# Attention of a macaron block, queries on partitions with one combined weight matrix, and the expert combine and its norm taken in batch by batch

## The chip, the cores and the metric

One Trainium2 chip, one of its cores. The metric is the device time of one execution in microseconds. Engines are called TensorE (PE in the profile, PEld for its weight loads), VectorE (DVE), ScalarE (ACT), GpSimd (POOL) and sp (SP, which here only issues DMAs).

## The reference, cut to what matters

The input has 8 batches of 1024 tokens of 128 numbers. An expert layer (top 2 of 8), an attention layer and the expert layer again are each added to `x`; each reads a layer norm of it.

```python
def attention(x):                                     # x is the layer norm Y of the stream
    xn = rms(x) * w_in
    # router: p_medium, p_full from the mean of xn; ssm_out: ema of xn along the tokens
    a1 = softmax(q1 @ k1.T * sc); a2 = softmax(q2 @ k2.T * sc)      # 1024 x 1024 per batch
    ctx = (a1 - slr_lam * a2) @ v                     # v has 32 columns
    mixed = ssm_out + (p_medium + p_full) * (ctx @ slr_wo)
    # last token: + p_full * (attention over 64 landmarks)
    out = x + rms(concat([mixed, xn]) @ mix_w) * w_out
    # + 0.1 * a chain of three small products of the mean of out ("bus")
    return out
x = x + 0.5 * experts(layernorm(x)); x = x + attention(layernorm(x)); x = x + 0.5 * experts(layernorm(x))
```

## The kernel before

`program` runs `moe_phase` (first), `attention_constants`, `norm_phase`, `attention_phase` and `moe_phase` (second) one after the other, each a block with a program written out by hand for each engine and semaphores between them. Engines take their instructions strictly in the order in which these programs write them.

**End of the first expert stage.** The rows of the experts have been scattered to `ytok` in HBM, two rows a token. `sp_both` reads both rows of eight token tiles (512 KB each) back, `pool_both` adds them (L585), `dve_both` adds them to `X` (L590) and takes the statistics of the layer norm (`bn_stats` L594, `bn_aggr` L598). `norm_phase` then makes `rstd` and `rmsin` of all 64 tiles at once.

**Attention.** Batch b is in its turn of 16 units while batch b+1 is prepared between the units. Preparation: `act_y` (L1233) makes Y, `act_xn` (L1240) xn; `pe_xT` (L1102) turns it; ScalarE evicts it as `xnT` (L1189, with an accumulator for the router) and rounded as `xnTh` (L1193); `dve_xTl` takes the rest. `pe_proj` (L1113 to L1115) makes Q and K of both softmaxes in three matmuls, `act_proj` (L1199) and `dve_proj` (L1259) evict them. `pe_v_r1` makes V (L1120), the column sum of Y (L1126) and the first products of the router; `dve_r1`, `dve_r2`, `dve_r3` are the router's chain, `dve_ema` the scan (L1274).

The logits are computed twice. `pe_p1` (L1165) has queries on partitions; `dve_p1` (L1334) takes the maximum over 512 keys, 32 of them a batch; the row maxima are turned (`pe_row`, L1181) and put as a 97th row into Q. `pe_st` (L1348) computes the logits again with keys on partitions, two tiles of keys by 512 queries a unit; `act_ex` (L1356) takes the exponential of 128x1024 with no bias, and `pe_pv` (L1365) multiplies by V and a column of ones straight from there, in float32 (two records a call). `dve_ct` evicts, `pe_mix` (L1383) multiplies by the output weights, and per tile `dve_mix` (L1398 to L1405) divides by the sums and adds `base` (L1144, L1145, L1150). `act_sq` (L1388), `dve_ms`, `pool_rr` (a power on GpSimd, L1414) and `dve_o2` (L1419) norm the output; `pe_bus` and `dve_bus` are the small chain; `pool_x`, `dve_x` write `X` and its statistics.

Batches 2 to 5 run in a loop of the engines (`Fori`), so tiles of `X` are addressed by a register there, and short copies (`yscale`, `ybus`, `mv`) stand between.

Of the kernel before, what the change touches and what calls it, by code (L numbers as in the profile page):

```python
# [13 lines left out]
P = 128  # L14
# [48 lines left out]
def moe_phase(nc, tag, persist, M, ins, first):  # L63
# [11 lines left out]
    with ExitStack() as ctx:  # L75
# [73 lines left out]
        st_done, out_done = sem("st_done"), sem("out_done")  # L149
# [438 lines left out]
        def dve_both(dve, k):  # L588
            dve.wait_ge(yy_done, k + 1)
            nc.vector.tensor_tensor(x_of(k), x_of(k), both(k)[:, 0, :, :], ALU.add).then_inc(x_done, 1)  # L590
            if first:
                dve.wait_ge(x_done, k + 1)
                for t in range(8 * k, 8 * k + 8):
                    i = nc.vector.bn_stats(bst[:, t, :], X[:, t, :])  # L594
                i.then_inc(st_done, 1)
                dve.wait_ge(st_done, k + 1)
                for t in range(8 * k, 8 * k + 8):
                    nc.vector.bn_aggr(stats[:, t, :], bst[:, t, :])  # L598
# [45 lines left out]
        def _(sp):  # L644
# [127 lines left out]
        def _(dve):  # L772
# [50 lines left out]
            for k in range(pieces):  # L823
                dve_both(dve, k)

        @block.gpsimd
        def _(pool):
# [25 lines left out]
            for k in range(pieces):  # L853
                pool_both(pool, k)


def norm_phase(nc, tag, persist, T, inner):

    stats, rstd = persist["stats"], persist["rstd"]
    TILES = T // P
    with ExitStack() as ctx:
        v = ctx.enter_context(nc.sbuf_tensor(tag + "v", [P, TILES], F32))
        r = ctx.enter_context(nc.sbuf_tensor(tag + "r", [P, TILES], F32))
        q = ctx.enter_context(nc.sbuf_tensor(tag + "q", [P, TILES], F32))
        link = ctx.enter_context(nc.semaphore(tag + "link"))
        block = ctx.enter_context(nc.Block(tag + "norm"))  # L870
        LINKS = 6

        @block.scalar
        def _(act):
            for n in range(2 if inner else 1):
                act.wait_ge(link, n * LINKS + 1)
                nc.scalar.activation(r[:, :], v[:, :], ACT.Sqrt).then_inc(link, 1)

        @block.vector
        def _(dve):  # L880
            def root(n, out):
                dve.wait_ge(link, n * LINKS + 2)
# [12 lines left out]
            nc.vector.tensor_scalar(v[:, :], stats[:, :, 1], LN_EPS, None, ALU.add).then_inc(link, 1)
# [86 lines left out]
def attention_phase(nc, persist, T, BATCH):  # L982

# [793 lines left out]
```

## Time and profile before

| what | us |
|---|---|
| median of 3 runs | 1876.76 (1875.77 to 1889.45) |
| the profiled execution | 1876.12 |
| its span | 1874.2 |
| TensorE busy in the span | 1488.1 (79%) |
| VectorE, ScalarE, GpSimd busy | 1156.9, 849.7, 663.6 |
| granted TensorE clock, mean | 0.895 of full speed |

A row of "windows" gives for a stretch (start and end in us from the span's start) its length, each engine's busy time with the number of its instructions in brackets, the granted TensorE clock (1.00 is 2.4 GHz, 0.50 is 1.2 GHz), the DMA share and GB/s. A row of "groups" gives line, engine, operation, output and inputs with partitions x elements and the count, then busy time in all, the mean of one in ns, and the engine's idle time before them with what ended it. A row of "instructions in order of time" gives start, duration, engine, line, what it writes and reads, its count, and in brackets the idle time before it and its releaser.

### The profile page before, as it was taken

The page shows a single profiled execution, that of the slowest core. Times are in us where ns is not written, and L with a number is a line of the kernel's source. Part 1 is how long each engine was busy: PE and PEld are TensorE (multiplying, and loading weights), DVE is VectorE, ACT ScalarE, POOL GpSimd, SP SyncE. Part 2 cuts the span into 40 slices and gives each one's busy share as a digit, 9 for nine tenths or more (in the row PEclk, how much of TensorE's full clock was granted, in tenths as well). Part 3 has the DMA queues.
Part 4 walks back from the last instruction along what each step waited for, and adds up shares of the span by engine and source line. Part 5 has one row for each costly group of instructions (what it writes and reads, how often), then busy time and mean ns, then how long its engine had stood idle before and what let it go on. Part 6 is the DMA issues. An engine that isn't in the chain of part 4 may idle for free. (4 is left out here: it accounts for less than half of the span.)

```text
span 1874.2 us, 22502 instructions
## 1 busy us (share of the span) xinstructions
PE 1488.1 (79%) x6168; PEld 975.0 (52%) x6168; DVE 1156.9 (62%) x3200; ACT 849.7 (45%) x1751; POOL 663.6 (35%) x630
## 2 busy tenths in 40 slices
PE   2269998999902799999999999996319999899960
PEld 2257776777701444444544444442317777777750
DVE  7768886566554545666566666644637887566632
ACT  2236666676603145443434444231105666667640
POOL 2756777444450000101010000001273777644443
PEclk9999999999956589998988989897559999999985
DMA  9756766766370000000000000000027766766629
GB/s 303 277 202 200 221 226 217 257 220 221 127 193 18 1 0 1 1 1 1 1 1 1 0 0 1 1 1 1 23 81 250 221 210 211 257 220 220 222 81 264
DMA packets 109414, 231.96 MB, mean 124 GB/s; under 512 B 15792, under 2 KB 65776, under 8 KB 98288
## 3 DMA queue, kind: packets, MB, share of 16 engines
q1 hardware_dynamic: 90032, 192.85, 32.3%
q0 software_dynamic: 18176, 37.52, 5.6%
q8 instruction: 45, 0.74, 0.2%
q14 instruction: 73, 0.60, 0.1%
q10 hardware_dynamic: 1088, 0.25, 0.1%
HBM read 171.51 MB, written 59.06 MB: 123 GB/s over the span
## 5 line engine op out<-in xcount | busy, mean ns | idle before, releaser
L563 POOL DMA_INDIRECT ytok<-ffn_ysb,ffn_rowid x312 | 312.0, 1000 | 322.6 <-ACT ffn_ysb L310 243.6
L508 DVE TENSOR_TENSOR ffn_hl<-ffn_h,ffn_hh 128x512 fp32r<-128x512 f32 x312 | 216.2, 693 | 166.1 <-ACT ffn_hh L296 164.0
L557 POOL DMA_INDIRECT xsort<-ffn_xnd,ffn_sidx x256 | 258.8, 1011 | 137.7 <-issue 77.1
L296 ACT ACTIVATE ffn_hh<-ffn_h 128x512 fp32r<-128x512 f32 x312 | 197.2, 632 | 227.8 <-DVE ffn_h L503 226.8
L1365 PE MATMUL at_psC<-at_Ex,a_V 128*33 128x512 f32 x512 | 266.1, 646 | 0.5 <-ACT at_Ex L1356 0.5
L503 DVE TENSOR_TENSOR ffn_h<-ffn_rg,ffn_psU 128x512 f32<-128x512 f32 x312 | 213.0, 683 | 70.8 <-PE ffn_psU L174 55.1
L289 ACT ACTIVATE ffn_rg<-ffn_psG 128x512 f32<-128x512 f32 x312 | 184.4, 591 | 71.9 <-PE ffn_psG L174 71.2
L1356 ACT ACTIVATE at_Ex<-at_psE 128x1024 f32<-128x1024 f32 x128 | 130.4, 1019 | 155.0 <-PE at_psE L1348 154.8
L1334 DVE TENSOR_REDUCE at_pmax<-at_psS 128x1 f32<-128x512 f32 x256 | 164.9, 685 | 49.7 <-PE at_psS L1165 48.2
L1414 POOL TENSOR_TENSOR at_rr<-at_ms,a_half 128x8 f32<-128x8 f32 x8 | 13.2, 1651 | 473.5 <-DVE at_ms L1410 473.5
L244 PE MATMUL ffn_psY<-ffn_hh,ffn_W 128*128 128x512 f32 x312 | 129.7, 416 | 13.4 <-ACT ffn_yTs L302 13.0
L172 PE MATMUL ffn_psG<-ffn_xsh,ffn_W 128*128 128x512 f32 x312 | 140.3, 450 | 0.0
L1165 PE MATMUL at_psS<-a_K,a_Q 96*128 96x512 f32 x256 | 121.0, 522 | 18.9 <-DVE at_pmax L1334 7.5
L173 PE MATMUL ffn_psG<-ffn_xsh,ffn_W 128*128 128x512 f32 x312 | 124.8, 400 | 0.0
L172 PE MATMUL ffn_psU<-ffn_xsh,ffn_W 128*128 128x512 f32 x312 | 124.6, 399 | 0.0
L174 PE MATMUL ffn_psU<-ffn_xsl,ffn_W 128*128 128x512 f32 x312 | 124.3, 398 | 0.0
L174 PE MATMUL ffn_psG<-ffn_xsl,ffn_W 128*128 128x512 f32 x312 | 123.9, 397 | 0.0
L173 PE MATMUL ffn_psU<-ffn_xsh,ffn_W 128*128 128x512 f32 x312 | 123.8, 397 | 0.0
L246 PE MATMUL ffn_psY<-ffn_hl,ffn_W 128*128 128x512 f32 x312 | 123.6, 396 | 0.0
L245 PE MATMUL ffn_psY<-ffn_hh,ffn_W 128*128 128x512 f32 x312 | 123.4, 396 | 0.0
L1365 PEld LDWEIGHTS at_psC<-at_Ex,a_V 128*33 128x33 f32 x512 | 49.2, 116 | 136.1 <-issue 123.6
L310 ACT ACTIVATE ffn_ysb<-ffn_psB,ffn_wgt 128x128 f32<-128x128 f32 x312 | 96.0, 365 | 6.0 <-PE ffn_psB L253 6.0
(269 smaller groups left out, 2575.7 us busy)
## 6 DMA issues: line engine op xcount, KB each, us to landing
ffn_W<-wsplit SPq DMA_DIRECT2D x78, 1024.0 KB, 5.2
ffn_W<-wsplit SPq DMA_DIRECT2D x78, 512.0 KB, 3.8
ffn_xs<-xsort SPq DMA_DIRECT2D x78, 260.0 KB, 3.9
ffn_ysb<-ytok SPq DMA_DIRECT2D x32, 512.0 KB, 6.6
wsplit<-ffn_W SPq DMA_DIRECT2D x8, 1536.0 KB, 7.5
ffn_ysb<-in_weights SPq DMA_DIRECT2D x8, 768.0 KB, 8.3
ytok<-ffn_ysb,ffn_rowid POOLq DMA_INDIRECT x312, 3.3
xsort<-ffn_blank SPq DMA_DIRECT2D x18, 260.0 KB, 2.5
```

What stands on the lines that cost most here:

```text
L172: nc.tensor.matmul(out, ah, bh, start=True, stop=False)
L173: nc.tensor.matmul(out, al, bh, start=False, stop=False)
L174: return nc.tensor.matmul(out, ah, bl, start=False, stop=True)
L289: nc.scalar.activation(rg[:, n % 2, :], psG[:, n % 2, 0:BLK], ACT.Relu).then_inc(relu_done, 1)
L296: nc.scalar.activation(hh[:, i % 2, f, :], h[:, n % 2, :], ACT.Copy).then_inc(hh_done, 1)
L503: nc.vector.tensor_tensor(h[:, n % 2, :], rg[:, n % 2, :], psU[:, n % 2, 0:BLK], ALU.mult).then_inc(hid_done, 1)
L508: nc.vector.tensor_tensor(hl[:, i % 2, f, :], h[:, n % 2, :], hh[:, i % 2, f, :].bitcast(F32), ALU.subtract).then_inc(hl_done, 1)
L557: pool.indirect_dma_start(xsort, bass.IndirectOffsetOnAxis(ap=sidx[:, t, r:r + 1], axis=0), xnd[:, ring(t), r, :], None).then_inc(scattere ...
L563: pool.indirect_dma_start(ytok, bass.IndirectOffsetOnAxis(ap=rowid[:, i, c:c + 1], axis=0), ysb[:, i % YR, c, :], None).then_inc(sent[i % ...
L1334: nc.vector.tensor_reduce(pmax[:, v, h:h + 1], psS[:, h, :], AX.X, ALU.max).then_inc(p1_done, 1)
L1356: nc.scalar.activation(Ex[:, u % 2, :], psE[:, u % 2, :], ACT.Exp, scale=SC).then_inc(ex_done, 1)
L1365: i = nc.tensor.matmul(psC[64 * m:64 * m + DH + 1, :], A["V1"][:, q, 2 * kp + j, :], Ex[:, u % 2, j * H:j * H + H], start=(kp == 0 and j = ...
```

## The change

The combine, the statistics and the roots move into attention, batch by batch: `sp_yy` reads the rows of a batch, `pool_sum` adds them and adds them to X, `dve_st` takes the statistics, `pool_roots` makes `rstd` and `rmsin` with powers on GpSimd. `norm_phase` is gone. The scale of the logits is folded into the query weights.

In attention the logits are computed once, with queries on partitions. For each of the 64 tiles of 128 queries: `pe_s` fills 128x1024 of PSUM for each of the two softmaxes (one buffer each), `dve_max` takes the negated maximum, `act_ex` the exponential with it as bias and with an accumulator for the sum, `dve_coef` makes the two coefficients from the sums and the router, `act_scale` multiplies the first matrix and `dve_pc` adds the second to it: one combined weight matrix. `pe_pt` turns it (eight 128x128 transposes into the two banks that the preparation uses too), `act_pt` evicts it, `pe_pv` multiplies it by V for a pair of tiles, `dve_ct` evicts, and `pe_mix` adds the three products of the output in PSUM, from where `dve_o` evicts it. The preparation of batch b+1 is six steps (0: xT; 1: V, router, column sum and the scan; 2 to 5: one projection each, with the router's later parts in 2 and 3), one in each of the tiles 0 to 5 of batch b. All batches are written out, with no loop.

```diff
@@ moe_phase: the combine stays only in the second expert stage
-            for k in range(3):
-                sp_both(sp, k)
...
+            if not first:
+                for k in range(3):
+                    sp_both(sp, k)
...
-            for k in range(pieces):
-                dve_both(dve, k)
+            if not first:
+                for k in range(pieces):
+                    dve_both(dve, k)
@@ attention_phase
+        def sp_yy(sp, b):
+            if b >= 2:
+                sp.wait_ge(xc_done, b - 1)
+            for r in (0, 1):
...
+                sp.dma_start(yy[:, b % 2, r, :, :], rows).then_inc(yy_in[b % 2], 16)
+        def pool_sum(pool, b):
+            pool.wait_ge(yy_in[b % 2], 32 * (b // 2 + 1))
+            nc.gpsimd.tensor_tensor(yy[:, b % 2, 0, :, :], yy[:, b % 2, 0, :, :], yy[:, b % 2, 1, :, :],
+                                    ALU.add).then_inc(yy_done, 1)
+            pool.wait_ge(yy_done, b + 1)
+            nc.gpsimd.tensor_tensor(x_of(b), x_of(b), yy[:, b % 2, 0, :, :], ALU.add).then_inc(xc_done, 1)
+        def pool_roots(pool, b):
...
+            link(nc.gpsimd.tensor_tensor(rstd[:, q, :], tmp[:, :], A["half"][:, :], ALU.pow))
...
+            link(nc.gpsimd.tensor_tensor(rmsin[:, q, :], tmp[:, :], A["half"][:, :], ALU.pow))
...
+        def pe_s(pe, n):
+            b, t, q = n // TT, n % TT, n // TT % 2
+            for m in (0, 1):
+                if n >= 1:
+                    pe.wait_ge(ex_done[m], n)
...
+                for h in (0, 1):
+                    i = nc.tensor.matmul(psE[:, m, half(h)], A["Q"][0:R, q, m, tile_cols(t)], A["K"][0:R, q, m, half(h)],
+                                         start=True, stop=True)
+                i.then_inc(s_ready[m], 1)
+        def dve_max(dve, n, m):
+            dve.wait_ge(s_ready[m], n + 1)
+            nc.vector.tensor_reduce(nmax[:, n % 2, m:m + 1], psE[:, m, :], AX.X, ALU.max, negate=True).then_inc(max_done[m], 1)
+        def act_ex(act, n, m):
+            act.wait_ge(max_done[m], n + 1)
...
+            nc.scalar.activation(Ex[:, n % 2, m, :], psE[:, m, :], ACT.Exp, bias=nmax[:, n % 2, m:m + 1],
+                                 accum_out=esum[:, n % 2, m:m + 1]).then_inc(ex_done[m], 1)
+        def act_scale(act, n):
+            act.wait_ge(coef_done, n + 1)
+            nc.scalar.activation(Ex[:, n % 2, 0, :], Ex[:, n % 2, 0, :], ACT.Copy,
+                                 scale=coef[:, n % 2, 0:1]).then_inc(sc_done, 1)
+        def dve_pc(dve, n):
+            dve.wait_ge(sc_done, n + 1)
+            dve.wait_ge(coef_done, n + 1)
+            nc.vector.scalar_tensor_tensor(out=Ex[:, n % 2, 1, :], in0=Ex[:, n % 2, 1, :], scalar=coef[:, n % 2, 1:2],
+                                           in1=Ex[:, n % 2, 0, :], op0=ALU.mult, op1=ALU.add).then_inc(pc_done, 1)
+        def pe_pt(pe, n):
+            pe.wait_ge(pc_done, n + 1)
+            for k in range(TT):
+                i = nc.tensor.transpose(psS[:, k // 4, tile_cols(k % 4)], Ex[:, n % 2, 1, tile_cols(k)], ident[:, :])
+            i.then_inc(pt_ready, 1)
+        def act_pt(act, n):
...
+            nc.scalar.activation(PT[:, pair % 2, :, tile_cols(n % 2)], psS[:, :, :].rearrange("p h (k c) -> p (h k) c", c=P),
+                                 ACT.Copy).then_inc(pt_done, 1)
+        def pe_pv(pe, pair):
...
+            for k in range(TT):
+                i = nc.tensor.matmul(psC[0:DH, 0:2 * P], A["V"][:, q, k, :], PT[:, pair % 2, k, :], start=k == 0, stop=k == TT - 1)
...
+        def pe_mix(pe, pair):
...
+                nc.tensor.matmul(out, ssmT[:, b % 3, k], A["mixA"][:, :], start=True, stop=False)
+                nc.tensor.matmul(out, xnT[:, b % 3, k], A["mixB"][:, :], start=False, stop=False)
+                i = nc.tensor.matmul(out, CT[:, pair % 2, tile_cols(j)], A["Wc"][:, :], start=False, stop=True)
...
@@ @block.tensor (inside: for n in range(NT))
+                if n + 1 < NT:
+                    pe_s(pe, n + 1)
...
+                pe_pt(pe, n)
+                if t % 2 == 0 and n >= 2:
+                    pe_pv(pe, n // 2 - 1)
+                if b + 1 < BATCH and t < STEPS:
+                    pe.wait_ge(pt_done, n + 1)
+                    pe_step(pe, b + 1, t)
+                if t % 2 == 1 and n >= 3:
+                    pe_mix(pe, (n - 3) // 2)
+                if b >= 1 and t in (4, 5, 6, 7):
+                    pe_bus(pe, b - 1, t - 4)
@@ @block.scalar
+                if n + 1 < NT:
+                    act_ex(act, n + 1, 0)
+                    act_ex(act, n + 1, 1)
+                act_pt(act, n)
+                if n + 1 < NT:
+                    act_scale(act, n + 1)
+                if b + 1 < BATCH and t < STEPS:
+                    act_step(act, b + 1, t)
+                if t % 2 == 1 and n >= 3:
+                    act_sq(act, (n - 3) // 2)
+                if b + 2 < BATCH and t == 5:
+                    act_y(act, b + 2)
+                if b + 2 < BATCH and t == 6:
+                    act_xn(act, b + 2)
@@ @block.vector
+                if n + 1 < NT:
+                    dve_max(dve, n + 1, 0)
+                    dve_max(dve, n + 1, 1)
+                    dve_coef(dve, n + 1)
+                if t % 2 == 0 and n >= 2:
+                    dve_ct(dve, n // 2 - 1)
+                if n + 1 < NT:
+                    dve_pc(dve, n + 1)
+                if b + 1 < BATCH and t < STEPS:
+                    dve_step(dve, b + 1, t)
+                if t % 2 == 1 and n >= 3:
+                    dve_o(dve, (n - 3) // 2)
+                if b + 2 < BATCH and t == 2:
+                    dve_st(dve, b + 2)
+                if b >= 1:
+                    if t == 2:
+                        dve_ms(dve, b - 1)
+                    if t == 3:
+                        dve_o2(dve, b - 1)
+                    if t in (4, 5, 6):
+                        dve_bus(dve, b - 1, t - 4)
+                if b >= 2 and t == 0:
+                    dve_x(dve, b - 2)
+                    dve_xst(dve, b - 2)
@@ @block.gpsimd
+            for b in range(BATCH):
+                if b + 2 < BATCH:
+                    pool_sum(pool, b + 2)
+                if b >= 1:
+                    pool_rr(pool, b - 1)
+                if b + 2 < BATCH:
+                    pool_roots(pool, b + 2)
+                if b >= 1:
+                    pool_x(pool, b - 1)
+                if b + 2 < BATCH:
+                    pool_xr(pool, b + 2)
```

## Rows read from the trace of the kernel before

**Rows 1.** Windows: combine, constants, attention's batches, second expert stage.
```profile
528.00:571.70 43.70, 0.00 (x0) 0.00 (x0) 28.00 (x136) 0.00 (x0) 18.74 (x9) 0.50 0.79 193
571.70:578.40 6.70, 0.64 (x4) 0.19 (x4) 5.18 (x16) 0.63 (x1) 2.05 (x4) 0.50 0.46 118
653.00:1281.00 628.00, 602.65 (x2135) 284.44 (x2133) 370.29 (x981) 262.09 (x529) 44.39 (x21) 0.93 0.00 1
1315.00:1874.20 559.20, 412.04 (x1922) 326.67 (x1922) 336.66 (x886) 273.10 (x573) 300.21 (x298) 0.86 0.59 189
```

**Rows 2.** Instructions in order of time, GpSimd: `rr` of batches 1 and 5.
```profile
856.48 1.65 POOL L1414 TENSOR_TENSOR at_rr<-at_ms,a_half 128x8 f32<-128x8 f32 x1 [64.70 <-DVE at_ms L1410]
...
1190.91 1.65 POOL L1414 TENSOR_TENSOR at_rr<-at_ms,a_half 128x8 f32<-128x8 f32 x1 [64.62 <-DVE at_ms L1410]
```

**Rows 3.** Groups by shape, of constants and attention (571 to 1316 us).
```profile
L1365 PE MATMUL at_psC<-at_Ex,a_V 128*33 128x512 f32 x512 | 266.1, 646 | 0.5 <-ACT at_Ex L1356 0.5
L1334 DVE TENSOR_REDUCE at_pmax<-at_psS 128x1 f32<-128x512 f32 x256 | 164.9, 685 | 49.7 <-PE at_psS L1165 48.2
L1356 ACT ACTIVATE at_Ex<-at_psE 128x1024 f32<-128x1024 f32 x128 | 130.4, 1019 | 155.0 <-PE at_psE L1348 154.8
...
L1144 PE MATMUL at_psM<-a_mixA,at_ssmT 128*128 128x128 f32 x128 | 27.1, 295 | 0.7 <-ACT at_base L1150 0.7
...
L1259 DVE SCALAR_TENSOR_TENSOR a_Q<-at_projh,a_sgnQ,at_psS 96x512 fp32r<-96x512 f32 x32 | 23.0, 743 | 10.5 <-ACT at_projh L1199 10.5
...
L1461 DVE TENSOR_TENSOR at_O<-at_O,at_psM 128x1024 f32<-128x1024 f32 x8 | 9.8, 1221 | 3.1 <-PE at_psM L1437 3.0
```

**Rows 4.** Instructions in order of time, ScalarE, first preparation.
```profile
592.53 0.69 ACT L1189 ACTIVATE at_xnT<-at_psS,a_w_in 128x512 f32<-128x512 f32 x1
...
593.21 0.68 ACT L1193 ACTIVATE at_xnTh<-at_psS,a_w_in 128x512 fp32r<-128x512 f32 x1
593.78 0.69 ACT L1189 ACTIVATE at_xnT<-at_psS,a_w_in 128x512 f32<-128x512 f32 x1
```

**Rows 5.** Windows of the first preparation and the first turn: TensorE's granted clock.
```profile
595.00:599.00 4.00, 2.93 (x6) 1.82 (x6) 1.44 (x2) 0.85 (x3) 0.00 (x0) 0.50 0.00 0
599.00:606.00 7.00, 5.82 (x18) 3.07 (x18) 4.07 (x6) 3.43 (x6) 0.00 (x0) 0.97 0.00 0
...
609.60:613.80 4.20, 4.19 (x22) 3.87 (x22) 1.24 (x2) 0.00 (x0) 0.00 (x0) 0.50 0.00 0
...
654.20:658.80 4.60, 0.00 (x0) 0.00 (x0) 0.00 (x0) 4.54 (x14) 1.05 (x1) 0.85 0.00 0
```

**Rows 6.** Instructions in order of time, GpSimd and VectorE in the combine.
```profile
534.42 2.34 POOL L585 TENSOR_TENSOR ffn_ysb<-ffn_ysb 128x1024 f32<-128x1024 f32 x1 [7.79 <-DMA ffn_ysb<-ytok]
536.79 1.23 DVE L590 TENSOR_TENSOR X<-X,ffn_ysb 128x1024 f32<-128x1024 f32 x1 [25.18 <-POOL ffn_ysb L585]
538.03 2.34 POOL L585 TENSOR_TENSOR ffn_ysb<-ffn_ysb 128x1024 f32<-128x1024 f32 x1 [1.27 <-DMA ffn_ysb<-ytok]
...
563.19 1.64 DVE L594 BATCH_NORM_STATS2 ffn_bst<-X 128x6 f32<-128x128 f32 x8
564.87 0.64 DVE L598 BATCH_NORM_AGGREGATE stats<-ffn_bst 128x2 f32<-128x6 f32 x8
```

**Rows 7.** Instructions in order of time, VectorE and TensorE: router chain, scan, column sum.
```profile
608.23 2.29 DVE L1274 TENSOR_TENSOR_SCAN at_ssmT<-a_lambdas,at_ema_in 128x1024 f32<-128x1024 f32 x1
...
609.91 3.57 PE L1126 MATMUL at_psS<-a_ones,at_Y 128*128 128x1 f32 x16
...
613.83 0.16 DVE L1286 COPY at_ysum<-at_psS 128x1 f32<-128x1 f32 x1 [2.98 <-PE at_psS L1127]
...
615.44 0.24 DVE L1301 TENSOR_SCALAR at_arow<-at_arow,at_arcn 1x64 f32<-1x64 f32 x1
```

**Rows 8.** Instructions in order of time: `Y` of batch 0, `o2` of the last batch.
```profile
586.83 3.18 ACT L1233 ACTIVATE at_Y<-X,at_yscale 128x128 f32<-128x128 f32 x8 [4.43 <-DVE at_yscale L1224]
...
1301.23 2.19 DVE L1419 SCALAR_TENSOR_TENSOR at_O<-at_O,at_rr,a_w_out 128x128 f32<-128x128 f32 x8 [1.76 <-POOL at_rr L1414]
```

More of the change, by code:

```diff
@@ L822, in _ @@
             dve_hl(dve, FS * NB - 1)
-            for k in range(pieces):
-                dve_both(dve, k)
+            if not first:
+                for k in range(pieces):
+                    dve_both(dve, k)
         @block.gpsimd
@@ L907, in attention_constants @@
+            if not first:
+                for k in range(pieces):
+                    pool_both(pool, k)
 def attention_constants(nc, persist, ins):
@@ L1641, in _ @@
-            act_r2(act, 0)
-            for h in (0, 1):
-                act_base(act, 0, 0, h)
-            for g in range(4):
-                act_row(act, 0, 0, g)
-            act_y(act, 1, False)
-            act_xn(act, 1)
-            over_batches(act, act_turn)
-            for t in range(TT):
-                act_sq(act, end, t)
+            for step in range(STEPS):
+                act_step(act, 0, step)
+            act_ex(act, 0, 0)
+            act_ex(act, 0, 1)
+            act_scale(act, 0)
@@ new lines, in _ @@
+            act_y(act, 1)
+            act_xn(act, 1)
+            for n in range(NT):
+                b, t = n // TT, n % TT
+                if n + 1 < NT:
[12 more added lines that the diff above has]
+                    act_xn(act, b + 2)
@@ L1667, in _ @@
-            dve_y(dve, 1, False)
-            over_batches(dve, dve_turn)
-            for t in range(TT):
-                dve_mix(dve, end, eq, t)
-            dve_ms(dve, end)
-            dve_o2(dve, end)
+            dve_st(dve, 0)
+            dve_st(dve, 1)
+            for step in range(STEPS):
+                dve_step(dve, 0, step)
+            dve_max(dve, 0, 0)
+            dve_max(dve, 0, 1)
+            dve_coef(dve, 0)
+            dve_pc(dve, 0)
+            for n in range(NT):
+                b, t = n // TT, n % TT
+                if n + 1 < NT:
[22 more added lines that the diff above has]
+                    dve_xst(dve, b - 2)
@@ L1673, in _ @@
+            end = NT // 2 - 1
+            dve_x(dve, BATCH - 2)
+            dve_xst(dve, BATCH - 2)
+            dve_ct(dve, end)
+            dve_o(dve, end)
+            dve_ms(dve, BATCH - 1)
+            dve_o2(dve, BATCH - 1)
             for k in range(3):
-                dve_bus(dve, end, k)
-            for piece in (1, 2, 3):
-                dve_x(dve, end, piece)
+                dve_bus(dve, BATCH - 1, k)
+            dve_x(dve, BATCH - 1)
+            dve_xst(dve, BATCH - 1)
         @block.gpsimd
```

919 lines of the change are left out of this document (344 added, 575 removed).

## The prediction, made blind

> **What bounds the kernel now.** I read first the busy time by stage [rows 1], because the change rewrites one stage only. The execution has two expert stages (0 to 528 us, 1315 to 1874) that the diff leaves alone but for the end of the first, and 787 us between them. In that middle the reader should see two things. From 528 to 571.7 TensorE does nothing: expert rows are read back (the DMA share is 0.79), added and normed. From 653 to 1281 TensorE is busy 602.7 of 628 us at a mean granted clock of 0.93, while VectorE has 370 and ScalarE 262: batches follow each other at TensorE's pace. Then I took the length of a batch from the one `rr` instruction that each has [rows 2]: 1190.91 - 856.48 over four batches is 83.6 us. So the old attention is bound by matmul work, with nearly no gaps. The rewrite has less matmul work; the question is what bounds it then.
>
> **What the change removes.** The second computation of the logits, half of the max instructions' count, the row transposes and the ones column are gone, and so is the separate combine and norm stage. On the clock of this execution the old middle ends at 1315.0 [rows 1]; I build the new middle from 528.0 on and compare its end.
>
> **The new loop, a tile of 128 queries.** VectorE's program is max 0, max 1, coefficients, combination `pc`, for tile n+1, and only then, after the step work, max 0 of tile n+2. `pc` waits for ScalarE's `scale`, which stands behind two exponentials and the copy of the turned weights of tile n. So nothing of two tiles' softmax overlaps on VectorE or ScalarE, and the loop is a serial chain:
> - max 0 over 128x1024 from PSUM: not in the trace; two halves of 0.685 make 1.37 at most, and the 1024-wide add with a PSUM operand took 1.22 [rows 3]. I take 1.22, near the row of the same width, and 0.04 to hand over: 1.26. Max 1 runs beside the first exponential.
> - two exponentials of 1024, 1.02 each in the row [rows 3]. Reading an accumulator makes the following instruction start 0.68 after a 512-wide one, where without it the start came 0.57 later [rows 4], so +0.1; a per-partition operand costs as much again. 1.13 each, bounds 1.02 and 1.21: 2.26.
> - the copy of the turned weights, 1024 wide: 0.92 to the next start. The two coefficient instructions lie beside it.
> - the scale, 1024 wide with a per-partition operand: 1.20 with its hand-over (bounds 0.92 and 1.25).
> - `pc`, 1024 wide, two operands: 1.19 to the next start (the 1.22 row; bounds 1.1 and 1.3).
>
> Sum 6.83 us, bounds 6.2 and 7.4. The prologue holds the first tile; 63 x 6.83 = 430 us.
>
> **What is added to the loop.** Six of a batch's eight tiles carry a step of the next batch's preparation, and most of that stands on VectorE behind `pc`, so it adds to the chain. TensorE starts a step only when the copy of tile n is done, 4.5 us into the tile. Its clock matters here: in a gap of 4.6 us it fell (mean 0.85, so 1.00 for some 3.2 of them and then 0.50), it was 0.50 through the one-column matmuls at 609.6 to 613.8, and at 0.97 to 1.00 in the projections before [rows 5]. The new tiles leave gaps of 3 to 8 us on TensorE ahead of the steps of tiles 0, 1, 3 and 5 (after its turn of tile n it waits for ScalarE), so I take those steps at 0.50. A step of six projection matmuls is 2.9 us there and 1.9 at full clock (6 in 2.93; 18 in 5.82) [rows 5]. Added, in a batch with everything in it:
> - tile 0, +8.2: six evictions on ScalarE behind the scale (2 x (0.68 + 0.57 + 0.57) = 3.6 [rows 4]) and the 0.7 subtraction end 3.5 late; then the X add and statistics of an older batch, 1.2 + 1.65 + 0.65 [rows 3, 6] = 3.5; 1.2 for weights times values begun at half clock.
> - tile 1, +10.2: 16 records of V and 16 of the column sum, both bound by weight loads (16 in 3.57 at half clock [rows 7]), and 0.9 of small ones: TensorE is done 12.4 into the tile. VectorE waits there in order, then does the router chain, 613.83 to 615.68 = 1.85, with the scan of 2.29 now inside it [rows 7], then an O copy of 0.4: 17.0.
> - tile 2, +5.4: router chain 1.5, two projection subtractions (0.743 each [rows 3], 0.65 from start to start), statistics 2.3 [rows 6], 0.2.
> - tile 3, +6.1: the second projection waits for the half-clock step, the O copy for the mix (12 records of 0.21 [rows 3]), then `o2`, 2.2 [rows 8].
> - tile 4, +1.7; tile 6, +0.3: two subtractions, bus pieces.
> - tile 5, +5.9: step, mix, O copy and bus in a row hold the next logits to 10.7, and eight `Y` instructions (3.2 [rows 8]) stand ahead of the exponentials: 2 more.
> - tile 7, +1.9: the next logits wait behind a bus piece that waits for O.
>
> That is 39.7 us, a batch of 94.3 against 83.6 now. Batch 0 has no older batch (29.4), batch 1 no X add (36.2), batch 6 no further `Y` and statistics (35.6), batch 7 no steps (9.2): 29.4 + 36.2 + 4 x 39.7 + 35.6 + 9.2 = 269 us.
>
> **Ahead and behind.** The combine that ran from 528.0 on now stands in attention. Between the last statistics (565.5 [rows 6]) and the constants (571.7) lay 6.2 us; the constants take 6.7 [rows 1] and, with the scaling put in, 0.5 more: attention begins at 541.5. Its prologue: rows land after 6.4 (the reads began at 528.0 [rows 1], the first add at 534.42 [rows 6]); two adds 4.7; statistics 2.3; the roots on GpSimd: two powers of 1.65 [rows 2] and six small ones which I put at 0.3 each (from below 0.1 to a power's 1.65), 5.2; `Y` and `xn` 5.7; the six steps without cover 4.4, 12.1, 5.3, 4.7, 4.2, 4.2; first tile 7.5; next `Y` and `xn` in ScalarE's way 3.1. 70 us. Tail after the last tile but one: turn, copy, weights times values at half clock, ct, mix, O, squares, power, `o2`, bus, X and statistics, 30 us (from `o2` on it is the chain of before, about 14 us).
>
> 541.5 + 70 + 430 + 269 + 30 = 1340.5, which is 25.5 later than 1315.0. The second expert stage is unchanged (559.2 us [rows 1]). The profiled execution took 1876.12 with a span of 1874.2, so 1.9 lies around the span; it is 0.6 below the median of 1876.76. 1874.2 + 25.5 + 1.9 = 1901.6, I say 1901: about 1.3% slower. The 43.7 us ahead of the constants [rows 1] shrink to 6.2 (that gain is certain, and given back in part by the longer prologue), but every batch is longer.
>
> **Where rule and row could turn it.** The rows show GpSimd idle for 1.27 us and then starting its next add at 538.03, just as VectorE's add of two SBUF operands (536.79 + 1.23) ended; the row names a DMA as the releaser [rows 6]. The Trainium skill (SBUF — State Buffer, "Who interferes with whom") says that VectorE instructions with two SBUF inputs and GpSimd instructions that read SBUF exclude each other for a whole instruction. By that rule, the trace agrees, GpSimd's adds can hold up `pc`. The sum above takes no such hold; rival 3 prices it from rows.
>
> **Rivals.**
> 1. *The clock holds.* If TensorE keeps full clock through the steps, tile 1 is 3.6 us shorter (32 of its records are bound by weight loads, which take half as long) and tiles 0, 3, 5 and 7 by 1.2, 1.0, 1.3 and 0.5: 7.6 a batch, 53 over seven, and 8 in prologue and tail. 1901 - 61 = 1840: faster. For it: the projections at 599 to 606 kept 0.97 with gaps of half a microsecond, and even tiles are dense. Against it: gaps of 3 to 8 us are as long as the one in which the clock fell, or longer [rows 5], and tile 1 has the one-column matmuls during which it fell. It decides from about half of the 61 us on (1871). 25%.
> 2. *The clock rises too late.* Weights times values, 16 records of 256 columns a pair, at the mean 0.52 per 512 columns [rows 3] 4.2 us, would be 6.9 at half clock, and ct and `pc` wait for them in tiles 0, 2 and 4: up to 13 a batch; half of that over 6.6 batches is 43: 1944. For it: a gap ahead of nearly each dense run. Against: a dense run of some 7 us would raise the clock within itself, as in 595 to 606. 13%.
> 3. *GpSimd holds up VectorE.* Four adds of 2.35 a batch (rows of experts twice, X twice) against `pc` and the subtractions: at most 9.4 a batch, 66 in all; half of it 33: 1934. For it: [rows 6]. Against: max, the longest part of VectorE's time, reads one operand from PSUM, and an add that meets it is over before `pc`. 14%.
>
> **How the numbers follow.** The forecast, clock down in odd tiles and the rest hidden, has 48%, with its own range 1876 to 1930: tiles of 6.5 or 7.2 us instead of 6.83 (somewhat over half of the way to the ends, as the terms don't all err together) are -21 and +23 over 63 tiles, and the prologue's small GpSimd instructions -1 and +5, or somewhat more if they take a power's time. A measurement here tells about 1% (19 us) from no change. Of the 48%, 20 lie under 1895.5 (within 1%) and 28 above. Faster by over 1%: rival 1, 25%. Slower: 28 + 13 + 14 = 55%. The range goes from rival 1's time to rival 2's: 1838 to 1948.
>
> **What would show it.** In the profile after: TensorE busy clearly under 90% from batch to batch and VectorE and ScalarE each near 55 to 65%, none of them full; a quiet tile (6 and 7) of 6.8 us from max to max; about 94 us from one `rr` to the next; in tile 1 VectorE waiting some 4 us for the column sum at granted clock 0.50; `pc` never starting earlier than the scale's end; the first logits 60 us after attention's first read. Wrong would be: `rr` to `rr` under 84 us, tile 1 at granted clock 1.00, `pc` waiting for ct instead of the scale, or GpSimd adds ending just as `pc` starts.

## The result, and the profile after

The changed kernel took 1964.17 us (median of 4 runs, 1962.66 to 1966.36), the kernel before 1880.43 on the same chip: a ratio of 1.044, 95% interval 1.0395 to 1.0485. It is slower, as forecast, but by 4.4% and not by 1.3%: 1964 lies above the range (1838 to 1948). The profiled execution has a span of 1961.9 us at a mean granted clock of 0.813.

The first reading is by stages. Constants start at 537.99 us and the first tile's max at 603.01; the last tile's `pc` ends at 1371.50, the last statistics at 1398.0. Against the prediction's sum, the start and prologue together came 2.0 us earlier, the tail took 3.5 less, and the loop from the second tile's max (609.49) to the last `pc` took 762 us instead of 699. So the whole miss is in the loop, but for 4.7 us in the second expert stage.

Instructions in order of time, GpSimd: the one `rr` of two batches that follow each other.

```profile
952.50 1.67 POOL L1353 TENSOR_TENSOR at_rr<-at_ms,a_half 128x8 f32<-128x8 f32 x1 [55.95 <-DVE at_ms L1349]
...
1054.90 1.67 POOL L1353 TENSOR_TENSOR at_rr<-at_ms,a_half 128x8 f32<-128x8 f32 x1 [55.94 <-DVE at_ms L1349]
```

A batch takes 102.4 us where 83.6 stood before [rows 2] and 94.3 was forecast. Windows of the kernel after (the stretch and its length; busy time of PE, PEld, DVE, ACT, POOL with instruction counts; granted clock; DMA share; GB/s): one whole batch, then pieces of tiles 1 to 4.

```profile
952.50:1054.90 102.40, 76.58 (x306) 55.12 (x306) 58.31 (x126) 51.86 (x101) 15.80 (x14) 0.68 0.00 1
...
1122.90:1130.40 7.50, 0.03 (x1) 0.00 (x0) 5.59 (x21) 3.27 (x6) 0.00 (x0) 0.55 0.01 2
1130.40:1143.90 13.50, 13.47 (x54) 11.80 (x55) 6.45 (x16) 2.35 (x8) 0.00 (x0) 0.50 0.00 0
1143.90:1145.70 1.80, 1.80 (x9) 1.50 (x7) 1.77 (x2) 1.13 (x2) 0.00 (x0) 0.50 0.00 0
1145.70:1150.20 4.50, 4.50 (x17) 1.97 (x16) 0.33 (x2) 3.16 (x5) 0.00 (x0) 0.79 0.00 0
1063.20:1066.80 3.60, 3.60 (x14) 2.69 (x12) 0.74 (x1) 0.59 (x1) 0.00 (x0) 0.50 0.00 0
1066.80:1070.50 3.70, 3.70 (x13) 2.88 (x12) 3.60 (x11) 0.69 (x4) 0.00 (x0) 0.50 0.00 0
```

In a batch no engine is full: TensorE is busy 75%, VectorE 57%, ScalarE 51%, at a mean clock of 0.68 where it was 0.93 before [rows 1]. After a gap of 7.5 us, which reaches into tile 1, TensorE works from 1130.4 to 1145.7 with nearly no pause, and the clock stays at its lower level (0.50, that is 1.2 GHz) through the values, the column sum, the mix, the next logits and the turn; it rises only within weights times values. The last two rows are the mix, and the logits with the turn, in tile 3, again all at 0.50.

What that does to equal work shows in one list of TensorE, in order of time. First come logits, turn and weights times values of tile 4. Behind the mark comes tile 0, where the clock was up by then: weights times values, the turn of `xn` (eight 128x128 records as well) and the next logits.

```profile
1066.80 2.07 PE L1248 MATMUL at_psE<-a_K,a_Q 96*128 96x512 f32 x4
1068.67 1.91 PE L1287 MATMUL at_psS<-ident,at_Ex 128*128 128x128 f32 x8
1070.51 4.59 PE L1305 MATMUL at_psC<-at_PT,a_V 128*32 128x256 f32 x16
...
1113.76 3.64 PE L1305 MATMUL at_psC<-at_PT,a_V 128*32 128x256 f32 x16
1117.33 1.10 PE L1101 MATMUL at_psS<-ident,at_xn 128*128 128x128 f32 x8
1118.18 1.17 PE L1248 MATMUL at_psE<-a_K,a_Q 96*128 96x512 f32 x4
```

Logits cost 2.07 or 1.17, a turn 1.91 or 1.10, weights times values 4.59 (the clock rises within it) or 3.64.

The chain within one tile, VectorE first, then ScalarE, from the same two engines' lists in order of time:

```profile
1102.57 2.34 DVE L1254 TENSOR_REDUCE at_nmax<-at_psE 128x1 f32<-128x1024 f32 x2
1106.25 0.17 DVE L1268 RECIPROCAL at_rec<-at_esum 128x2 f32<-128x2 f32 x1 [1.34 <-ACT at_Ex L1262]
1106.45 0.16 DVE L1271 TENSOR_TENSOR at_coef<-at_rec,at_pl 128x2 f32<-128x2 f32 x1
1108.13 1.28 DVE L1281 SCALAR_TENSOR_TENSOR at_Ex<-at_Ex,at_coef 128x1024 f32<-128x1024 f32 x1 [1.52 <-ACT at_Ex L1275]
1109.33 0.42 DVE L1336 COPY at_O<-at_psM 128x256 f32<-128x256 f32 x1
1111.56 2.36 DVE L1254 TENSOR_REDUCE at_nmax<-at_psE 128x1 f32<-128x1024 f32 x2 [1.81 <-PE at_psE L1248]
...
1103.81 1.11 ACT L1262 ACTIVATE at_Ex<-at_psE,at_nmax 128x1024 f32<-128x1024 f32 x1 [1.36 <-DVE at_nmax L1254]
...
1106.95 1.15 ACT L1275 ACTIVATE at_Ex<-at_Ex,at_coef 128x1024 f32<-128x1024 f32 x1
```

From max 0 (1102.57) to the instruction behind `pc` (1109.33) is 6.76 us; 6.83 was forecast. The next tile starts 2.2 us later still, because its logits stand on TensorE behind a bus piece that waits for O.

Two more pairs answer the prediction's questions. In tile 1 VectorE waits for the column sum, and in tile 6 GpSimd's adds meet VectorE (in order of time, three engines):

```profile
1134.51 3.57 PE L1112 MATMUL at_psS<-a_ones,at_Y 128*128 128x1 f32 x16
1138.42 0.16 DVE L1195 COPY at_ysum<-at_psS 128x1 f32<-128x1 f32 x1 [3.90 <-PE at_psS L1113]
...
1096.67 2.27 DVE L1271 TENSOR_TENSOR at_coef<-at_rec,at_pl 128x2 f32<-128x2 f32 x1
1099.15 0.41 DVE L1312 COPY at_CT<-at_psC 32x256 f32<-32x256 f32 x1 [0.22 <-PE at_psC L1305]
1100.15 2.29 DVE L1281 SCALAR_TENSOR_TENSOR at_Ex<-at_Ex,at_coef 128x1024 f32<-128x1024 f32 x1 [0.59 <-ACT at_Ex L1275]
...
1096.57 2.35 POOL L1019 TENSOR_TENSOR at_yy<-at_yy 128x1024 f32<-128x1024 f32 x1
1098.99 2.37 POOL L1022 TENSOR_TENSOR X<-X,at_yy 128x1024 f32<-128x1024 f32 x1
```

The wait is 3.90 us, as forecast. The product of two numbers per partition takes 2.27 us instead of 0.16 and ends (1098.94) as the add that started before it ends (1098.92); `pc` takes 2.29 instead of 1.28. The Trainium skill (SBUF — State Buffer, "Who interferes with whom") has this as an exclusive lock held for a whole instruction; by that rule, the trace agrees.

### The profile page after: what moved, and what is told of

Same layout as the page of the kernel before. It is cut to its first block and busy times, and to the rows that moved or that the text cites. A ratio compares the mean times of both kernels' runs of the same rounds, so it can differ in the third digit from the quotient of the medians.

```text
span 1961.9 us, 22305 instructions
## 1 busy us (share of the span) xinstructions
PE 1435.5 (73%) x6294; PEld 1090.0 (56%) x6294; DVE 1158.0 (59%) x2924; ACT 980.8 (50%) x1971; POOL 723.2 (37%) x700
## 5 line engine op out<-in xcount | busy, mean ns | idle before, releaser
L1262 ACT ACTIVATE at_Ex<-at_psE,at_nmax 128x1024 f32<-128x1024 f32 x128 | 142.2, 1111 | 155.6 <-DVE at_nmax L1254 155.6
L1254 DVE TENSOR_REDUCE at_nmax<-at_psE 128x1 f32<-128x1024 f32 x128 | 150.2, 1214 | 24.2 <-PE at_psE L1248 24.2
L1305 PE MATMUL at_psC<-at_PT,a_V 128*32 128x256 f32 x512 | 138.2, 431 | 0.0
L1287 PE MATMUL at_psS<-ident,at_Ex 128*128 128x128 f32 x512 | 97.4, 354 | 46.4 <-DVE at_Ex L1281 24.4
L1287 PEld LDWEIGHTS at_psS<-ident,at_Ex 128*128 128x128 f32 x512 | 84.3, 187 | 68.2 <-issue 35.9
L1281 DVE SCALAR_TENSOR_TENSOR at_Ex<-at_Ex,at_coef 128x1024 f32<-128x1024 f32 x64 | 86.7, 1355 | 54.1 <-ACT at_Ex L1275 54.1
```

Of the source, the lines that this page charges most:

```text
L1254: nc.vector.tensor_reduce(nmax[:, n % 2, m:m + 1], psE[:, m, :], AX.X, ALU.max, negate=True).then_inc(max_done[m], 1)
L1287: i = nc.tensor.transpose(psS[:, k // 4, tile_cols(k % 4)], Ex[:, n % 2, 1, tile_cols(k)], ident[:, :])
```

## Experiments

The length of a batch below is from max 0 of one tile to max 0 of the same tile a batch later, in batches 2 to 4, read from VectorE's list; the clock is that of a window of one batch. The kernel before was run beside each group (medians 1881.3 to 1884.0).

| run | us (median of 4) | ratio to before, 95% interval | batch, us | clock |
|---|---|---|---|---|
| changed kernel | 1964.2 | 1.040 to 1.049 | 102.4 | 0.68 |
| e1_add_pieces | 1960.4 | 1.037 to 1.045 | 102.4 | |
| e2_one_column | 1937.6 | 1.025 to 1.033 | 99.0 | 0.69 |
| e3_filled_gaps | 1920.0 | 1.016 to 1.025 | 94.5 to 96.4 | 0.88 |
| e4_max_ahead | 1920.1 | 1.016 to 1.024 | 95.6 | 0.70 |
| e5_order | 1859.3 | 0.982 to 0.989 | 88.8 | 0.75 |
| e6_pc_first | 1958.4 | 1.035 to 1.042 | 102.4 | |
| e7_y_later | 1959.8 | 1.037 to 1.043 | 102.0 to 102.4 | |
| e8_scale_twice | 1992.2 | 1.054 to 1.060 | 105.8 | 0.66 |
| e9_order_fills | 1775.2 | 0.940 to 0.944 | 74.9 to 78.2 | 0.78 |
| e10_full_clock | 1893.3 | 1.004 to 1.007 | 92.1 to 92.2 | 0.93 |
| e11_combine_first | 1976.4 | 1.048 to 1.052 | 99.6 to 102.2 | |
| e12_wide_sum | 1753.3 | 0.928 to 0.934 | 71.6 to 74.0 | 0.88 |

**Does the lock in tile 6 explain the miss?**

```
 def pool_xr(pool, b):
-    nc.gpsimd.tensor_tensor(x_of(b), x_of(b), Y[:, :, :], ALU.add).then_inc(xr_done, 1)
+    for t in range(TT):
+        xt = X[:, b * TT + t, :]
+        i = nc.gpsimd.tensor_tensor(xt, xt, Y[:, t, :], ALU.add)
+    i.then_inc(xr_done, 1)
...
```

> GpSimd's three adds of a batch (two for the expert rows, one of Y into X) are each cut into eight of 128x128; the work is the same. Theory: a GpSimd add and a VectorE instruction with two SBUF operands exclude each other for a whole instruction, so in tile 6 the coefficient product (2.26 instead of 0.16 us) and pc (2.29 instead of 1.27) now wait at most 0.3 us each. Tile 6 goes from 10.4 to about 7.5, six batches have it: 15 to 18 us less, about 1948. Rival: the coefficient product and pc are late in tile 6 for another reason (Y ahead of the exponentials); then tile 6 stays at 10.4 and the time within 3 us of 1964.

Measured: 1960.4, only 4 us less, and a steady batch stays at 102.4. Theory and rival both missed: tile 6 did fall, from 10.4 to 9.1, but tile 0 rose from 14.4 to 15.1 and tile 2 from 13.8 to 14.2. TensorE's list of that run, around tile 0, shows why:

```profile
897.57 0.48 PE L1337 MATMUL at_psM<-a_Wc,at_CT 32*128 32x128 f32 x2
902.65 0.76 PE L1387 MATMUL at_psM<-a_expand,at_pubb 128*128 128x128 f32 x2 [4.60 <-DVE at_O L1343]
903.06 2.05 PE L1255 MATMUL at_psE<-a_K,a_Q 96*128 96x512 f32 x4
904.92 1.91 PE L1294 MATMUL at_psS<-ident,at_Ex 128*128 128x128 f32 x8
906.75 4.09 PE L1312 MATMUL at_psC<-at_PT,a_V 128*32 128x256 f32 x16
```

The mix of tile 7 now runs at full clock and is done early, but what comes next waits for VectorE (4.60 us, 2.49 before). The clock falls in that longer gap and comes up later against the work: the turn takes 1.91 and weights times values 4.09, where the changed kernel had 1.67 and 3.64 in the same place. What was saved ahead of the rise is given back behind it. In tile 6 itself the hold had also covered another wait: with the adds in pieces the coefficient product takes 0.16 and `pc` 1.26, but `ct`, which stands ahead of `pc`, now waits 2.42 us for weights times values (VectorE's list of that run):

```profile
995.72 0.41 DVE L1319 COPY at_CT<-at_psC 32x256 f32<-32x256 f32 x1 [2.42 <-PE at_psC L1312]
```

**Column sum alone, and filled gaps.** The first of these two kernels leaves out seven of the eight column sums.

```
-for t in range(TT):
-    nc.tensor.matmul(psS[:, 1, 32:33], Y[:, t, :], A["ones"][:, 0:1], start=(t == 0), stop=(t == TT - 1))
+nc.tensor.matmul(psS[:, 1, 32:33], Y[:, 0, :], A["ones"][:, 0:1], start=True, stop=True)
```

> Of the eight column sums of Y on TensorE one is left, so the bus lacks seven eighths of the mean of Y. Theory: in tile 1 VectorE waits 3.9 us for the column sum at half clock, and seven eighths of its 3.57 us fall away on the path: 3.1 us a batch, seven batches and the prologue, 25 us less, about 1940; tile 1 goes from 17.4 to 14.3. Rival: something else is as late in tile 1 (the mix records that stand behind, ScalarE's scaled copies), and the time falls by under 8 us.

Measured: 1937.6, 26.6 less; tile 1 went from 17.4 to 14.4. Here the whole stretch is at half clock, before and after, and no other tile gave anything back: the term of the prediction holds.

The second fills gaps of TensorE with extra matmuls ("fills") into a bank that nothing reads then; one of several places is shown.

```
+def pe_fill(pe, n, k):
+    if k and n >= 3:
+        pe.wait_ge(ct_done, n // 2 - 1 + n % 2)
+        for j in range(k):
+            nc.tensor.matmul(psC[:, :], A["wpH"][:, 0:P], A["wpH"][:, :], start=True, stop=True)
...
+pe_fill(pe, n, (0, 28, 0, 20, 0, 11)[t])
 pe.wait_ge(pt_done, n + 1)
 pe_step(pe, b + 1, t)
```

> TensorE gets extra fp32r matmuls of 512 columns into the bank of psC, which nothing reads then, in its gaps: 8 and 28 in tile 1, 20 in tile 3, 11 in tile 5, 7 in tile 6, 8 in tile 7; all the work of the changed kernel stays. Theory (rival 1 of the prediction, priced): the loss is TensorE's half clock after gaps. With the gaps filled the granted clock of a steady batch goes from 0.68 to over 0.9, tile 1 loses about 5 us (values, column sum and mix at full clock), tiles 3 and 5 about 3 each, tiles 2, 4, 6 and 7 about 1 each: 12 to 15 a batch, 80 to 100 us in all, 1865 to 1885. Other theory: the loop is bound by the chain on VectorE and ScalarE whatever TensorE's clock; then the batch stays over 98 us and the time over 1935. Where a fill overruns its gap it costs up to 2 us a tile.

Measured: 1920.0, 44 less, with the clock at 0.88. Neither theory held: the gain is half of what the first expected. TensorE's list of that run shows two reasons. Some fills overran (the one in tile 6 held the turn by 1 us), and the clock still fell in tile 1: the values and the one-column sum ran at full clock (1.97 and 1.95 us in batch 4), and the mix right behind them at half (3.8 us).

**Closer fills.** The column sum was made 128 columns wide, in place of one, and the fills were fitted to the gaps (two edits at once, not tried apart):

```
-nc.tensor.matmul(psS[:, 1, 32:33], Y[:, t, :], A["ones"][:, 0:1], start=(t == 0), stop=(t == TT - 1))
+nc.tensor.matmul(psS[:, 1, 2 * P:3 * P], Y[:, t, :], A["ones"][:, :], start=(t == 0), stop=(t == TT - 1))
...
+pe_fill(pe, n, (0, 30, 0, 22, 0, 12)[t])
```

> The changed kernel with gaps filled again, closer: extra matmuls of 512 columns (8 and 30 in tile 1, 22 and 4 in tile 3, 12 in tile 5, 3 in tile 6, 15 in tile 7), and the column sum of Y made 128 columns wide instead of one, since the clock fell during it in the run with filled gaps. Theory: the prediction's sums hold at full clock (94.3 a batch at the clock it assumed, 7.6 less at full clock: 86.7) and the excess of 8.1 is half clock in the mix, the logits, the turn and weights times values that I had put at full clock: granted clock over 0.95, a batch of 86 to 91 with overruns of the fills, 1850 to 1895 in all. Rival: the excess has other causes (locks, order); then a batch stays over 93 at that clock, the time over 1915.

Measured: 1893.3, inside the expected range of the time. The clock (0.93) and the steady batches (92.1 to 92.2) missed theirs; batch 5 takes 86.6 and batch 6 85.4. A window of 90 us of that run:

```profile
880.00:970.00 90.00, 79.44 (x395) 58.58 (x394) 57.74 (x125) 51.86 (x101) 15.81 (x13) 0.93 0.00 1
```

And TensorE's list there, tile 1: values, small records, column sum, then logits and turn.

```profile
899.43 1.97 PE L1112 MATMUL at_psS<-a_wv,at_xnT 128*128 128x32 f32 x16 [0.67 <-ACT at_PT L1303]
901.33 0.39 PE L1116 MATMUL at_psS<-at_rsum,a_w 128*64 128x1 f32 x4
901.65 2.05 PE L1118 MATMUL at_psS<-a_ones,at_Y 128*128 128x128 f32 x16
...
905.95 1.19 PE L1256 MATMUL at_psE<-a_K,a_Q 96*128 96x512 f32 x4
906.98 1.04 PE L1295 MATMUL at_psS<-ident,at_Ex 128*128 128x128 f32 x8
```

A sum of 128 columns costs 2.05 us, where one column wide cost 1.95, and now mix, logits and turn behind it run at full clock. The steady batches that stay at 92 have GpSimd's three adds: tiles 6 and 7 take 11.1 and 11.7 there, and 7.3 and 8.3 in batch 6, which has none. Directly the lock costs 3.1 of it (VectorE's list):

```profile
956.08 2.26 DVE L1279 TENSOR_TENSOR at_coef<-at_rec,at_pl 128x2 f32<-128x2 f32 x1
...
959.55 2.28 DVE L1289 SCALAR_TENSOR_TENSOR at_Ex<-at_Ex,at_coef 128x1024 f32<-128x1024 f32 x1 [0.89 <-ACT at_Ex L1283]
```

Behind that late `pc` TensorE had a gap of 2.59 us, the clock fell, and tile 7's fills overran at half clock, which is the fills' own cost. So a lock that cost nothing at the low clock costs when the clock is up.

**Which waits set a tile?**

```
+dve_pc(dve, n + 1)
 dve_ct(dve, n // 2 - 1)
-dve_pc(dve, n + 1)
```

> The changed kernel with one edit: pc ahead of ct on VectorE. In its trace pc started 1.8 us after scale's end in tile 2, 0.6 in tile 4 and 0.35 in tile 0, behind ct that waited for weights times values at half clock. Theory: this wait is a small part of the excess, since VectorE waits there for the step of TensorE next anyway: 1 to 2.5 us a batch, 8 to 18 in all, about 1950. Rival (rival 2 of the prediction as the main cause): pc's wait for ct is the excess of the even tiles; then over 4 us a batch, under 1935.

Measured: 1958.4, 6 less and under both expectations; tile 5 lost 2.1 us, tiles 0, 4 and 6 gained as much, and a batch stayed at 102.4. Of tiles 0, 2 and 4, where rival 2 saw the cost, none became shorter.

```
-if b + 2 < BATCH and t == 5:
+if b + 2 < BATCH and t == 6:
     act_y(act, b + 2)
-if b + 2 < BATCH and t == 6:
+if b + 2 < BATCH and t == 7:
     act_xn(act, b + 2)
```

> The changed kernel with Y and xn of the next but one batch made in tiles 6 and 7 instead of 5 and 6, which also moves GpSimd's three adds from tile 6 to tile 7. Theory: eight Y ahead of the exponentials cost 0.7 us in tile 6 and the adds 1.9 there (tile 6 takes 8.5 without them, in batch 6); the adds now meet pc of tile 7 or the instructions of tile 0: 0 to 2.5 us a batch less, 1950 to 1964. Rival: the prediction's 2 us for Y holds, and the adds meet nothing any more: 4 us a batch, 24 in all, 1940.

Measured: 1959.8, as the theory had it: tile 6 fell to 8.7, tile 7 rose to 10.3.

```
+nc.scalar.activation(sq[:, :, :].rearrange("p t d -> p (t d)"), Ex[:, n % 2, 0, :], ACT.Copy,
+                     scale=coef[:, n % 2, 0:1])
 nc.scalar.activation(Ex[:, n % 2, 0, :], Ex[:, n % 2, 0, :], ACT.Copy, scale=coef[:, n % 2, 0:1])
```

> The changed kernel with the scale of each tile done twice on ScalarE, first into a scratch tile: 1.06 to 1.15 us more between copy and scale, all else as it was. Theory (the chain max, exponential, exponential, copy, scale, pc sets every tile): 1.1 more in odd tiles and in tiles 0 and 6, less in tiles 2 and 4 where pc waits for ct anyway: 50 to 70 us more, 2014 to 2034. Rival: TensorE sets the loop and the chain has room; then under 20 us more.

Measured: 1992.2, 28 more, between theory and rival. Tiles 0, 3 and 7 took 1.0 to 1.1 longer, tile 2 half of that, tiles 1, 5 and 6 nothing. The chain sets only some tiles; in the others TensorE's work at half clock ends later and covers an instruction more on ScalarE.

**The combine put back.** The expert rows are summed ahead of the constants, as in the kernel before:

```
+if first:
+    for k in range(pieces):
+        sp_both(sp, k)
...
 def pool_sum(pool, b):
-    pool.wait_ge(yy_in[b % 2], 32 * (b // 2 + 1))
...
+    pass
```

> The changed kernel with one part undone: the expert rows are summed into X ahead of the constants, as in the kernel before; attention reads no expert rows, GpSimd has one add a batch instead of three; statistics stay in attention. Theory: constants start about 33 us later (near 571), the prologue is 11 to 14 us shorter (rows and two adds), and in the loop nothing is won, since tile 6 without adds was absorbed in steady batches: 15 to 25 us more, 1979 to 1989. Rival: the rows and adds in the loop cost as much as the stage they replace; then 1966 or less.

Measured: 1976.4, 12 more, between theory and rival. Constants start at 573.38 and the first max at 625.36, 22.4 later than in the changed kernel; the loop gives back 9.7 of it, since some of its batches are at 99.6. So the move of the combine is a gain by itself, of 12 us in this kernel.

**Order.** TensorE makes the logits of tile n+2 right behind the turn of tile n, and VectorE takes their max ahead of `pc`:

```
 pe_pt(pe, n)
+if n + 2 < NT:
+    pe_s(pe, n + 2)
...
 dve_coef(dve, n + 1)
+dve_max(dve, n + 2, 0)
+dve_max(dve, n + 2, 1)
...
 dve_pc(dve, n + 1)
```

> Only the order is changed: TensorE makes the logits of tile n+2 right after the turn of tile n, and VectorE takes their max ahead of pc of tile n+1, so the exponentials of the next tile no longer wait for pc, for the step and for max. Theory (the serial chain of 6.83 us with the steps behind it sets the loop): a batch falls from 102.4 to 75 to 88 us, the time to 1780 to 1865, below the kernel before; VectorE and ScalarE go to over 65% busy in the loop. Rival: TensorE's work at its low clock bounds the loop (76.6 us busy of a batch); then the batch stays over 93 and the time over 1900.

Measured: 1920.1, 44 less: short of the theory's range, and on the rival's side. Squares on ScalarE and `ct` on VectorE, in order ahead of what the next tile needs, now waited for work of TensorE (2.3 to 3.3 and 3.0 to 4.2 us). The next run moves those behind:

```
 act_pt(act, n)
+if t % 2 == 0 and n >= 4:
+    act_sq(act, n // 2 - 2)
...
+if b >= 2 and t == 0:
+    pe_bus(pe, b - 2, 3)
```

> The order of the run before (logits and max one tile further ahead), and four more moves of order: pc stands ahead of ct on VectorE; the squares of O stand one tile later on ScalarE, behind the exponentials; Y and xn are made in tiles 6 and 7 instead of 5 and 6; on TensorE the second bus piece stands ahead of the mix of tile 5 and the fourth goes to tile 0 of the next batch. In the run before, ScalarE's next exponentials stood behind squares that wait for O, which waits for the mix at half clock, and pc stood behind ct. Theory: what holds the loop is order (each engine waits in order for work that the next tile does not need); without it TensorE is busy over 85% of a batch, its clock rises to over 0.85, a batch falls from 95.6 to 72 to 84 us, the time from 1920 to 1780 to 1845. Rival: the half clock itself holds the batch, since gaps stay; then a batch stays over 90 and the time over 1885.

Measured: 1859.3, 1.5% below the kernel before, but above the expected 1845: the batch came to 88.8 at a clock of 0.75, not over 0.85. Order alone leaves gaps. The next run mends two waits of TensorE (3.65 us for a bus piece, 2.7 for the correction of the scan's last column), has GpSimd's adds in pieces and fills one gap:

```
+if b >= 1 and t == 5:
+    pe_bus(pe, b - 1, 1)
...
+if b + 1 < BATCH and t == 3:
+    dve_r3(dve, b + 1)
...
+if t == 0 and b + 1 < BATCH:
+    pe_fill(pe, n, 11, True)
```

> The re-ordered kernel of the run before, and five more edits: the second bus piece at the head of tile 5 on TensorE and VectorE (the mix of tile 5 had waited 3.65 us for it), the correction of the scan's last column ahead of max in tile 3 (TensorE had waited 2.7 us), GpSimd's adds in pieces of 128x128 (the coefficient product had taken 2.29 in tile 7), and 11 extra matmuls of TensorE in its gap of 3.2 us in tile 0, so that values and column sum come at full clock. Theory: the loop is held by TensorE's half clock after gaps, so fewer and filled gaps shorten what follows them as well: a batch from 88.8 to 76 to 83 us, the time from 1859 to 1775 to 1825. Rival: what is saved in one place is lost where the clock next rises, as in the runs with one edit, whose steady batch stayed at 102.4; then a batch stays over 86 and the time over 1840.

Measured: 1775.2, at the lower edge of the expected range. Its batches differ (74.9 to 78.2). The edits were not taken apart.

```
+nc.tensor.matmul(psS[:, 1, 2 * P:3 * P], Y[:, t, :], A["ones"][:, :], start=(t == 0), stop=(t == TT - 1))
...
+if t == 2 and n >= 8 and b + 1 < BATCH:
+    pe_fill(pe, n, 7, True)
```

> The kernel of the run before with order and fills (1775), and two edits: the column sum of Y is 128 columns wide instead of one (at full clock its 16 records took 2.05 us in the run with closer fills, against 3.2 to 3.6 one column wide, during which the clock fell), and seven extra matmuls fill TensorE's gap of 2 us at the end of tile 2. Theory: the half clock of tiles 1 and 3 is what is left; mix, turn and logits there go to full clock, 3 to 5 us less in tile 1 and 2 to 4 in tile 3: a batch from 73 to 78 down to 66 to 72, 1715 to 1750 in all. Rival: the other engines bound the loop by now (VectorE is busy 55 of 76 us, and its waits are for ScalarE); then a batch stays over 73 and the time over 1760.

Measured: 1753.3, 3 us above the expected range: 22 us less, ratio 0.931 to the kernel before. Window of one batch:

```profile
811.42:884.08 72.66, 66.16 (x325) 46.53 (x325) 55.21 (x125) 51.02 (x102) 20.79 (x34) 0.88 0.06 15
```

TensorE is busy 91% of it, fills included, at 0.88. The rewritten attention beats the old one once its order and its clock are looked after.

## Why the prediction missed

The step that failed first is the one on the clock. The prediction said "so I take those steps at 0.50" of the steps behind long gaps, and all else stood at the means of an attention that ran at 0.93: the mix as "12 records of 0.21 [rows 3]" (it took 3.7 us, not 2.5), logits, turn and weights times values likewise. And against rival 2 it said that "a dense run of some 7 us would raise the clock within itself, as in 595 to 606". That rested on one run of projections [rows 5]. In tile 1 TensorE was busy for 15 us on end and the clock stayed low. The second step that failed is smaller: of GpSimd's adds it said "The sum above takes no such hold", and in tile 6 they held VectorE for 3.1 us (2.1 at the coefficient product, 1.0 at `pc`).

Tile by tile, in us (the tile's chain of 6.83 and what the prediction added; its full-clock column takes off rival 1's terms):

| tile | forecast | measured, batch 3 | forecast, full clock | closer fills, batch 5 |
|---|---|---|---|---|
| 0 | 15.0 | 14.4 | 13.8 | 13.4 |
| 1 | 17.0 | 17.4 | 13.4 | 13.4 |
| 2 | 12.2 | 13.8 | 12.2 | 12.0 |
| 3 | 12.9 | 14.6 | 11.9 | 12.4 |
| 4 | 8.5 | 9.6 | 8.5 | 8.5 |
| 5 | 12.7 | 13.2 | 11.4 | 9.7 |
| 6 | 7.1 | 10.4 | 7.1 | 8.9 |
| 7 | 8.7 | 9.0 | 8.2 | 8.3 |
| sum | 94.3 | 102.4 | 86.7 | 86.6 |

Batch 5 has one of GpSimd's three adds (in the changed kernel it took 100.7). With the clock held up the terms come out, but for tile 5 (1.7 too long) and tile 6 (1.8 too short); that the sums agree to 0.1 is luck, as these two cancel. At the clock that the kernel really has they are 8.1 a steady batch short, 63 us over the loop. Of the 8.1, tiles 2, 3 and 4 have 4.4, and with the closer fills that is gone: there the cause was the clock. Tile 6 has 3.3; with the clock up it took 11.1 with three adds, 8.9 with one and 7.3 with none (batches 4, 5 and 6; batch 6 makes no `Y` either), where 7.1 was forecast: there it is mainly the hold.

- *The chain.* 6.76 measured for 6.83, in the tiles that it sets. But no steady tile took 6.8 from max to max, as was foretold of tiles 6 and 7 (10.4 and 9.0), and an instruction more on ScalarE cost 28 us and not 50 to 70, so it sets fewer tiles than the prediction said.
- *Tile 1.* The wait for the column sum (3.90 us for "some 4", clock 0.50) and its price were right.
- *Ahead and behind.* 2.0 and 3.5 us under the forecast. The combine's move is a gain, as said.
- *Rival 1.* Its mechanism is real and its size was too small: 7.6 a batch was forecast; with closer fills batches 2 to 4 went from 102.4 to 92.2, batch 5 from 100.7 to 86.6, so 10 to 14. But the kernel went the other way: the clock was down more than assumed, not less.
- *Rival 2.* Nearest in time (1944) and half right: in tiles 2, 4 and 6 weights times values begin at half clock, but the clock rises within them (4.5 to 4.6 us against 3.64 in tile 0; "6.9" was too much). Its sign was seen: `pc` waited for ct and started 0.7, 1.8 and 0.6 us after the scale's end in tiles 0, 2 and 4. That wait alone is not the cost, as the run with `pc` first shows; what it and the hold cost together at this clock was not tried.
- *Rival 3.* GpSimd does hold VectorE, 3.1 us in tile 6, but taking that away alone gave 4 us of time in all: 1.8 of it came out again in tile 6 as the wait of ct, and 1.3 in tiles 0, 2 and 4.

The second expert stage, whose code is the same, took 563.6 us by its first instruction and 558.9 before. In the runs above it took 561.4 to 564.3 wherever it was read. Why was not tried and stays open.

## What to carry to other kernels

When a rewrite takes matmul work away from a loop that TensorE had filled, ask first what clock is left: gaps put not only the next step but everything until the clock rises at the lower level. Price such a loop at both levels throughout, and forecast between the two. A saving of 1 or 2 us ahead of a rise can come to nothing, so try edits in groups that close gaps, with order first and filler matmuls last.

## What the runs showed of the hardware

The Trainium skill (TensorE: Matmul & The Clock Gate, "HAM oscillation — how this bites in real kernels") tells of a loop whose matmul bursts each begin throttled after a wait, and advises to keep the bursts together; by that the trace agrees, with 0.68 in a loop of gaps and 0.88 to 0.93 in the runs that filled most of them.

I had not expected these:
- The clock stayed at 0.50 through 15.3 us of nearly unbroken TensorE work in tile 1, most of them records of 1, 32 or 128 columns (weight loads were busy 11.80 of the first 13.50 us).
- Batches settle to one length, 102.4 us, under edits that shorten a tile by 1.3 to 2.1 us (pieces, `pc` first, Y later), while other edits settle at 99.0, 95.6, 92.2 or 88.8 and a lengthening at 105.8. In the runs whose batches settled these lengths lie evenly apart: an edit left the settled batch as it was or moved it by whole steps (the column sum took 3.0 off tile 1 and 3.4 off the batch), so what a single edit gave here is not what it saves. The tiles named with each run show where it is paid back; that the clock's rise does it is shown in rows only for the run in pieces.
- A column sum of 128 columns took 2.05 us at full clock and one of a single column 1.95, both bound by the weight loads of the 16 records (weight loads were busy 1.87 of 1.99 us and 1.86 of 1.87).
